# A seventeenth batch at the seam of two halves, and a PSUM bank for each product of the last batch

**Profile.** How to read it: one execution, slowest core, us unless ns; L and a number is a source line. 1 busy time by engine, 2 the same in 40 slices (tenths; PEclk the granted TensorE clock), 3 DMA queues, 4 the chain that set the end, 5 groups by cost and what they waited for, 6 DMA issues and landing times.

```text
span 1337.3 us, 23580 instructions
## 1 busy us (share of the span) xinstructions
PE 1235.7 (92%) x7408; PEld 1108.7 (83%) x7408; DVE 963.4 (72%) x2275; ACT 728.0 (54%) x1449; POOL 598.1 (45%) x583
## 2 busy tenths in 40 slices
PE   3589999999999998569999999999999999999976
PEld 2468888888888887458999999999899999999965
DVE  3788888888888885378577667766876686678641
ACT  5755566656655531256565555565655565556431
POOL 2565555556565543244345334534453444345310
PEclk9799999999999999789999999999999999999997
DMA  6422333432322311332011111110111011101000
GB/s 226 126 71 87 98 96 111 126 89 86 86 86 86 100 43 48 128 111 91 28 41 64 32 36 58 47 47 31 63 47 47 31 63 47 47 31 64 1 17 31
DMA packets 42683, 92.64 MB, mean 69 GB/s; under 512 B 4752, under 2 KB 22288, under 8 KB 42640
## 3 DMA queue, kind: packets, MB, share of 16 engines
q1 hardware_dynamic: 42640, 92.11, 21.8%
HBM read 62.67 MB, written 16.78 MB: 59 GB/s over the span
## 4 chain that ended last, share of the span: by engine, by line
PE 41%; DVE 10%; issue 4%; ACT 2%; POOL 0%; DVEq 0%; DMA 0%; POOLq 0%; ACTq 0%
PE ps_t L1561 6%; PE ps_f L84 6%; PE ps_f L86 6%; PE ps_f L85 6%; PE ps_o L84 3%; PE ps_o L86 3%; PE ps_o L85 3%; DVE neg_row_max L1382 3%; PE ps_s L84 3%; PE ps_s L85 3%; PE ps_s L86 3%; DVE probs_t_lo L1396 2%; DVE bn L1348 1%; DVE x L1404 1%; DVE y_t_lo L1409 1%
## 5 line engine op out<-in xcount | busy, mean ns | idle before, releaser
L1155 POOL TENSOR_SCALAR probs<-probs,row_inv,tanh_gates 128x1024 f32<-128x1024 f32 x128 | 153.7, 1201 | 228.9 <-DVE row_inv L1389 223.8
L1243 ACT ACTIVATE probs_t_hi<-ps_t 128x512 fp32r<-128x512 f32 x256 | 138.6, 595 | 119.1 <-PE ps_t L1561 119.0
L1382 DVE TENSOR_REDUCE neg_row_max<-ps_s 128x1 f32<-128x1024 f32 x128 | 155.6, 1216 | 61.6 <-PE ps_s L86 61.3
L1234 ACT ACTIVATE probs<-ps_s,neg_row_max 128x1024 f32<-128x1024 f32 x128 | 143.3, 1120 | 58.8 <-DVE neg_row_max L1382 58.8
L1396 DVE TENSOR_TENSOR probs_t_lo<-ps_t,probs_t_hi 128x512 fp32r<-128x512 f32 x256 | 163.9, 682 | 9.8 <-ACT probs_t_hi L1243 9.7
L84 PE MATMUL ps_o<-probs_t_hi,v_t_lo 128*128 128x256 f32 x512 | 152.7, 298 | 4.0 <-DVE x L1404 4.0
L1561 PEld LDWEIGHTS ps_t<-ident,probs 128*128 128x128 f32 x1024 | 116.8, 140 | 44.3 <-POOL probs L1155 16.8
L1561 PE MATMUL ps_t<-ident,probs 128*128 128x128 f32 x1024 | 138.1, 276 | 15.3 <-DVE probs_t_lo L1396 8.3
L86 PE MATMUL ps_o<-probs_t_hi,v_t_hi 128*128 128x256 f32 x512 | 145.5, 284 | 0.0
L85 PE MATMUL ps_o<-probs_t_lo,v_t_hi 128*128 128x256 f32 x512 | 145.4, 284 | 0.0
L84 PE MATMUL ps_f<-a_w_hi,y_t_lo 128*128 128x384 f32 x384 | 134.4, 350 | 3.8 <-ACT ps_f L1277 1.7
(11 more groups left out here) (213 smaller groups left out, 3277.6 us busy)
## 6 DMA issues: line engine op xcount, KB each, us to landing
x_ln<-in_x SPq DMA_DIRECT2D x16, 512.0 KB, 3.5
ctx<-in_ctx SPq DMA_DIRECT2D x16, 512.0 KB, 5.2
x_res<-in_x SPq DMA_DIRECT2D x16, 512.0 KB, 6.2
x_dram<-x SPq DMA_DIRECT2D x16, 512.0 KB, 5.3
x2in<-x_dram SPq DMA_DIRECT2D x16, 512.0 KB, 3.2
ctx_stage<-in_ctx SPq DMA_DIRECT2D x16, 512.0 KB, 4.1
ctx_stage<-in_ctx_t SPq DMA_DIRECT2D x16, 512.0 KB, 3.7
out<-z SPq DMA_DIRECT2D x16, 512.0 KB, 2.7
```

Source lines behind the costliest of these rows:

```text
L1155: nc.gpsimd.tensor_scalar(pr[n % 2][:, :], pr[n % 2][:, :], rinv[:, n:n + 1], tg[:, 0:1], ALU.mult, ALU.mult).then_inc(prob_r, 1)
L1234: nc.scalar.activation(pr[n % 2][:, :], ps_s[n % 2][:, :], ACT.Exp, bias=nmx[:, n:n + 1], accum_out=rsum[:, n:n + 1]).then_inc(exp_r, 1)
L1243: nc.scalar.activation(pth[g % 2][:, 4 * h:4 * h + 4, (n % GT) * P:(n % GT + 1) * P], ps_t[h][:, :].rearrange("p (k t) -> p k t", t=P), AC ...
L1382: nc.vector.tensor_reduce(nmx[:, n:n + 1], ps_s[n % 2][:, :], AX.X, ALU.max, negate=True).then_inc(max_r, 1)
```

**Starting point.**

| what | value |
| --- | --- |
| median of 3 runs | 1338.82 us (1338.69 to 1342.55) |
| profiled execution | 1339.07 us |
| its span | 1337.3 us |
| TensorE matmuls busy | 1235.7 us, 92% of the span |
| VectorE busy | 963.4 us, 72% |
| ScalarE busy | 728.0 us, 54% |
| GpSimd busy | 598.1 us, 45% |
| mean granted TensorE clock | 0.971 of full speed |

**Computes.**

```python
    x = x + tanh(g_xattn[0]) * autocorrelation(layernorm(x), ctx, ctx)       # FFT along the rows, top 9 lags
    x = x + tanh(g_ffn[0])   * routed_lora_ffn(layernorm(x), W0, b0, ...)    # W0, router and 8 experts of rank 16
    x = x + tanh(g_xattn[1]) * attention(ctx, layernorm(x), ctx)
    x = x + tanh(g_ffn[1])   * clamped_lora_ffn(layernorm(x), W1, b1, ...)

    # attention(k, q, v), for each batch: 1024 x 1024 scores over 128 rows
    scores = einsum('bcn,bcm->bnm', k, q) / sqrt(128)
    out    = einsum('bnm,bcm->bcn', softmax(scores), v)

    # clamped_lora_ffn
    z = x @ W.T + b
    u = einsum('bsd,edr->ebsr', x, A)
    m = einsum('ebsr,ero,e->bso', u, B, p_scores)
    out = z + minimum(0.5 * norm(z) / (norm(m) + 1e-6), 1.0) * m             # norms over a row
```

**Change tried.** The first half's pipeline runs its loading and splitting stage for one more batch, number 16, which is batch 0 of the second half: x2 of batch 0 is loaded instead of x, ctx of batch 0 again, and the layer norm's scale gets the factor that the scores need. The split tiles, the identity, the gates and the tile x2 move to a `Shared` object that outlives the first block. The second half drops its own preparation of batch 0. The first half no longer waits for the last store of x2; waits on `x2_out` stand where the second half needs the stores. In the second half's end, chunks 1 and 2 of z and the two halves of m of the last batch get banks of `ps_s`, chunk 1 is multiplied before u is transposed, the order of work on VectorE and ScalarE is changed, and the last sum and store are cut in two halves.

```diff
+class Shared:
+    def __init__(self, nc):
+        self.ctx = ExitStack()
+        self.ident = self.ctx.enter_context(nc.sbuf_tensor("ident", [P, P], FP))
+        self.tg = self.ctx.enter_context(nc.sbuf_tensor("tanh_gates", [P, 4], FP))
...
+        self.x2_out = self.ctx.enter_context(nc.semaphore("x2_out"))
...
+        def ahead(b):
+            return not isinstance(b, int) or 0 <= b <= B
...
-                sp.dma_start(c[:, :], ctx_in[b]).then_inc(c_in, 16)
+                sp.dma_start(c[:, :], ctx_in[0 if at(b, B) else b]).then_inc(c_in, 16)
...
-                sp.dma_start(xq[:, :], x[b]).then_inc(xq_in, 16)
+                if at(b, B):
+                    sp.wait_ge(x2_out, 16)
+                sp.dma_start(xq[:, :], x2_dram[0] if at(b, B) else x[b]).then_inc(xq_in, 16)
...
             store(B - 1)
-            sp.wait_ge(x2_out, 16 * B)
...
+                scale = float(L) if at(b, B) else 1.0
+                chx.add(nc.gpsimd.tensor_scalar(rs0[:, :], xssq[:, :], scale / D, scale * LN_EPS,
+                                                ALU.mult, ALU.add))
...
             def period(b, s):                       # GpSimd
-                if has(b + 2):
+                if ahead(b + 2):
                     x_mean(b + 2)
                     c_low(b + 2)
                     x_rstd(b + 2)
                 if has(b - 1):
                     x1_bias(b - 1)
                 if has(b):
                     z_half(b, 0)
-                if has(b + 2):
+                if ahead(b + 2):
                     q_low(b + 2)
                 if has(b):
                     z_half(b, 1)
...
             def period(b, s):                       # ScalarE
-                if has(b + 2):
+                if ahead(b + 2):
                     x_sum(b + 2)
                     c_high(b + 2)
                     x_squares(b + 2)
...
 # second half
+        def last(b):
+            return isinstance(b, int) and b == B - 1
+        def z_bank(b, n):
+            return ps_f if n == 0 or not last(b) else ps_s[0][:, cols(n - 1)]
+        def m_bank(b, h):
+            return ps_s[1][:, cols(h)] if last(b) else ps_f[:, :]
...
         def _(sp):
-            sp.dma_start(x2[0][:, :], x2_dram[0]).then_inc(x2_in[0], 16)
-            sp.dma_start(c[:, :], ctx_in[0]).then_inc(c_in, 16)
-            sp.dma_start(ident[:, :], consts[:, IDENT, :]).then_inc(const_in, 16)
...
+            sp.dma_start(c[:, :].rearrange("p (k c) -> p k c", c=P), ctx_t[0]).then_inc(ct_in, 16)
             for n in range(2):
                 sp.dma_start(stage[n][:, :], SPLITS[n][0]).then_inc(stage_in[n], 16)
+            sp.wait_ge(x2_out, 16 * (B - 1))
+            for s in range(2):
+                sp.dma_start(x2[s][:, :], x2_dram[s]).then_inc(x2_in[s], 16)
...
-            store(B - 1)
+            for h in range(2):
+                sp.wait_ge(out_r, B + h)
+                sp.dma_start(out[B - 1][:, cols(h)], z[:, cols(h)]).then_inc(out_done, 16)
...
-            rstd_x2(0)                              # GpSimd
-            c_low(0, 0)
-            q_low(0, 0)
-            pool.wait_ge(tanh_done, 1)
             normalise(0, 0)
...
-            c_high(0, 0)                            # ScalarE
-            q_high(0, 0)
...
             z_squares(B - 2, 1)
+            y_high(B - 1)
             z_squares(B - 2, 2)
-            y_high(B - 1)
             u_out(B - 1)
             u_high(B - 1)
+            z_squares(B - 1, 0)
+            z_squares(B - 1, 1)
             m_out(B - 1, 0)
             m_out(B - 1, 1)
-            for n in range(CHUNKS):
-                z_squares(B - 1, n)
+            z_squares(B - 1, 2)
...
-            x2_stats(0, 0, 0)                       # VectorE
-            ln_x2(0, 0)
...
             residual(B - 1, 1, 3)
+            x3_stats(B - 1, 1)
+            ln_x3(B - 1, 1, True)
             add_x3(B - 2, 0, 0)
             add_x3(B - 2, 0, 1)
             add_bias(B - 2, 2)
-            x3_stats(B - 1, 1)
-            ln_x3(B - 1, 1, True)
+            y_low(B - 1)
             add_x3(B - 2, 0, 2)
-            y_low(B - 1)
             add_clamped_m(B - 2)
...
             def m_product(b, h):                    # TensorE
                 if h == 0:
                     pe.wait_ge(ut_lo, b + 1)
+                    if last(b):
+                        pe.wait_ge(exp_r, TILES * B)
-                else:
+                elif not last(b):
                     pe.wait_ge(sq_m, 2 * b + 1)
...
             uz_product(B - 1, 0, range(KT))
+            uz_product(B - 1, 1, range(KT))
             u_transpose(B - 1)
             m_product(B - 1, 0)
             m_product(B - 1, 1)
-            uz_product(B - 1, 1, range(KT))
             uz_product(B - 1, 2, range(KT))
```

More of the change, by code:

```diff
@@ L79, in end, with close @@
         assert self.n == self.per, (self.n, self.per)
+class Shared:
[3 more added lines that the diff above has]
+        self.tg = self.ctx.enter_context(nc.sbuf_tensor("tanh_gates", [P, 4], FP))
+        self.ch = self.ctx.enter_context(nc.sbuf_tensor("ctx_hi", [P, D], FR))
+        self.cl = self.ctx.enter_context(nc.sbuf_tensor("ctx_lo", [P, D], FR))
+        self.qh = self.ctx.enter_context(nc.sbuf_tensor("q_hi", [P, D], FR))
+        self.ql = self.ctx.enter_context(nc.sbuf_tensor("q_lo", [P, D], FR))
+        self.x2 = self.ctx.enter_context(nc.sbuf_tensor("x2", [P, D], FP))
+        self.x2_out = self.ctx.enter_context(nc.semaphore("x2_out"))
+    def close(self):
+        self.ctx.close()
 def exact3(nc, out, stat, mov, start, stop):
@@ L108, in correlation_and_routed_ffn @@
         fh, fl = sb("f_hi", [P, N_SPLIT, P], FR), sb("f_lo", [P, N_SPLIT, P], FR)
-        cst = sb("cst", [P, N_CONST - N_SPLIT, P])
+        cst, ident = sb("cst", [P, IDENT - N_SPLIT, P]), sh.ident
         not_first = sb("not_first", [P, 1])
-        c, ch, cl = sb("ctx", [P, D]), sb("ctx_hi", [P, D], FR), sb("ctx_lo", [P, D], FR)
+        c, ch, cl = sb("ctx", [P, D]), sh.ch, sh.cl
         xq, xr = sb("x_ln", [P, D]), sb("x_res", [P, D])
-        qh, ql = sb("q_hi", [P, D], FR), sb("q_lo", [P, D], FR)
+        qh, ql = sh.qh, sh.ql
         vr = [sb(f"v_re_{s}", [P, D]) for s in range(2)]
@@ L122, in correlation_and_routed_ffn @@
         y = zr
-        x1, x2 = sb("x1", [P, D]), sb("x2", [P, D])
+        x1, x2 = sb("x1", [P, D]), sh.x2
         yh, yl = sb("ln_x1_t_hi", [P, KT, P], FR), sb("ln_x1_t_lo", [P, KT, P], FR)
@@ L131, in correlation_and_routed_ffn @@
         onehot = sb("onehot", [P, E, NR])
-        gates, tg = sb("gates", [P, 2]), sb("tanh_gates", [P, 2])
+        gates, tg = sb("gates", [P, 4]), sh.tg
         pows = sb("pows", [P, 1])
@@ L288, in period @@
                                  consts[:, 0:N_SPLIT, :]).then_inc(consts_in, 16)
-                    sp.dma_start(cst[:, :, :], consts[:, N_SPLIT:N_CONST, :]).then_inc(consts_in, 16)
-                    sp.dma_start(gates[:, 0:1], g_x[0:1].partition_broadcast(P)).then_inc(gates_in, 16)
-                    sp.dma_start(gates[:, 1:2], g_f[0:1].partition_broadcast(P)).then_inc(gates_in, 16)
+                    sp.dma_start(cst[:, :, :], consts[:, N_SPLIT:IDENT, :]).then_inc(consts_in, 16)
+                    sp.dma_start(ident[:, :], consts[:, IDENT, :]).then_inc(consts_in, 16)
+                    for layer in range(2):
+                        sp.dma_start(gates[:, 2 * layer:2 * layer + 1],
+                                     g_x[layer:layer + 1].partition_broadcast(P)).then_inc(gates_in, 16)
+                        sp.dma_start(gates[:, 2 * layer + 1:2 * layer + 2],
+                                     g_f[layer:layer + 1].partition_broadcast(P)).then_inc(gates_in, 16)
                     load_stages(range(0, 1))
@@ L494, in period @@
                 if at(b, -2):
-                    act.wait_ge(consts_in, 32)
+                    act.wait_ge(consts_in, 48)
                     nc.scalar.activation(fh[:, :, :], kc[:, 0:N_SPLIT * P].rearrange("p (n f) -> p n f", f=P),
@@ L507, in period @@
                 if at(b, -2):
-                    act.wait_ge(gates_in, 32)
+                    act.wait_ge(gates_in, 64)
                     nc.scalar.activation(tg[:, :], gates[:, :], ACT.Tanh).then_inc(tanh_done, 1)
-                if has(b + 2):
+                if ahead(b + 2):
                     x_ln(b + 2)
@@ L844, in weights_back @@
                     for g in blocks(h):
-                        ins = nc.tensor.transpose(ps_b[:, blk(g)], c1[:, blk(g)], cst[:, IDENT - N_SPLIT, :])
+                        ins = nc.tensor.transpose(ps_b[:, blk(g)], c1[:, blk(g)], ident[:, :])
                     ins.then_inc(wt_mm, 1)
@@ L873, in transpose_y @@
                         ins = nc.tensor.transpose((ps_h, ps_t)[h][:, blk(k)], y[:, blk(4 * h + k)],
-                                                  cst[:, IDENT - N_SPLIT, :])
+                                                  ident[:, :])
                     ins.then_inc(yt_mm, 1)
@@ L895, in transpose_h @@
```

(68 more changed lines are left out.)

20 lines of the change are left out of this document (5 added, 15 removed).

**Estimate beforehand.** The prediction took TensorE as nearly always busy, standing still or waiting on other engines only at the seam and the end. Its terms, -13.8 - 1.2 + 1 - 12 = -26 us, gave 1313 us, range 1307 to 1319.5.

**Effect.** New time over old: 0.974, so faster.

The changed kernel takes 1305.04 us (1303.79 to 1305.66) against 1338.76 us (1337.0 to 1342.55): a ratio of 0.974, 95% interval 0.9727 to 0.9752, so the median is 33.7 us less.

A forecast was written before the change was run, and what follows sets the result against it.

The forecast's parts named there:

- The seam: Between the halves: the chain of store landing, loads, layer norm and splits leaves TensorE's path, 1.3 us stays: -13.8 us.
- the first scores: Start of the second half: first score products, at the lower clock after the pause before, come faster by about 1.2 us.
- The 17th batch: First half, period 14: 5 to 6 us more ScalarE and 5 us more GpSimd work, mostly hidden in idle time: +1 us.
- The end: Kernel's end, 34.0 us between two VectorE adds: -10.6 us with 31 of 72 matmuls at lower clock, -15 at full; taken -12.
- The rival: Batch 16's work ahead of batches 14 and 15, and loads crowding the second half's start, outweigh gains: about 1344 us; slower 0.02.

**Why the prediction had the direction right and the size wrong.**

The change made the kernel 33.7 us faster, and the main cause is that two stretches in which TensorE waited got shorter: at the seam the time from the first half's last matmul to the first scores fell from 15.4 to 1.9 us, and in the kernel's end the time behind the last residual add fell from 46.2 to 29.5 us, because most waits there went and, with them, every stretch at half clock. The seam with the new first loads alone made the kernel 16.9 us faster (ratio to the time before 0.9874, 0.9844 to 0.9904), the end alone 14.6 us (ratio 0.9891, 0.9865 to 0.9916).

The forecast was 26 us less, and the two traces differ by 34.5 (the medians by 33.7), so 8.5 us were missed: 4.7 in the end, 2.3 ahead of the first store of x2, 0.9 in the charge for the 17th batch, 0.5 in the first scores and 0.4 in the rest of the second half, less 0.25 at the seam's pause. With the end alone put right the sum would have been 1308.3 us, inside the range of 1307 to 1319.5; it took the smaller misses, all but one on the same side, to carry the time below it.

**The seam, forecast at -13.8 us and -1.2 us for the first scores: right.** The trace gives -13.55 and -1.7 us. The chain of the last store's landing, loads, layer norm and splits left the path as a whole. What stays is TensorE's 1.53 us for the change of blocks.

**The 17th batch, charged with +1 us: too much.** From the first store of x2 to the first half's last matmul it is 430.0 against 429.9 us, a difference that two traces with the 17th batch and six without it bear out. GpSimd's first sum of period 14 came 2.3 us late and lost its idle time of 4.12 us, but TensorE's end of the half didn't move.

**The end, forecast at -12 us: the term that was mis-sized.** It measured -16.7 us. The forecast counted the matmuls rightly (72 of z and u, 6 of m) but took a time between two cases: 31 of the 72 at 0.32 us, as before (-10.6), or all at 0.17 us (-15). The better case came, and a little more: from the end of TensorE's products for the batch before to the last add of z it took 34.0 us before and 18.0 after, so -16.1, and the halved last sum and store gave another 0.6. The forecast treated the clock as a property of the stretch that might or might not come back. The runs show that it fell at two places, each behind pauses of TensorE, and the change clears both:

- A pause of 4.0 us ahead of the last transposes. Behind it the granted clock was 0.50, the transposes took 2.0 us and most of chunk 0's products 0.32 us each. With only the order of work on VectorE and ScalarE changed, so that the layer norm of the last batch comes earlier, the pause was gone, the transposes took 1.1 us, chunk 0 ran at 1.00, and the end got 7.4 us shorter. With the order left as it was and the pause filled with 24 matmuls whose result is never read, the kernel got 2.5 us faster (ratio 0.9981, 0.9969 to 0.9993) and chunk 0 ran at 1.00. That run moves no useful work, so what it gains is the clock.
- The short products of u and m behind chunk 0, with pauses of 0.93, 0.84, 1.41 and 1.41 us; all but the 0.84 are waits for the one shared bank. With the pause ahead of the transposes gone but the bank still shared, the clock fell here all the same, at the end of the first m product and so behind the first two pauses, and stood at 0.50 through the first part of chunk 1. With separate banks and the order of products that they allow, without the earlier layer norm, the clock was 1.00 through chunk 1, m and chunk 2, and the end got 8.6 us shorter. Here only the pause of 0.84 us is left. Banks and order were not run apart, and this stretch was not filled with other matmuls, so that the pauses lower the clock here too is argued, not shown.

The two parts' 7.4 and 8.6 us, with 0.6 us for the halved last sum and store, make 16.6 of the 16.7 us; single executions of the same end differ by up to 2 us, so a sum this close is partly luck. In both runs with the whole new end the clock stayed at 1.00 from the last transposes to the last product, and TensorE's longest pause there is 1.57 us.

The Trainium skill, "TensorE: Matmul & The Clock Gate", section "Loop structure matters more than you think", says that the loop nest decides whether matmuls keep the full clock. The traces agree: the same 72 products ran partly at 0.50 in the kernel before and wholly at 1.00 in the changed one, by what stood between them. The same page of the Trainium skill, section "A second HAM failure mode: psum-queue depth-cycling", tells of a kernel whose clock swings because TensorE idles briefly but often between groups of matmuls. The u and m products over one shared bank look like such a stretch: the clock fell to 0.50 behind pauses of 0.93 and 0.84 us. Here three of the four pauses came from sharing one bank, and they were gone with separate banks.

**The first loads, not in the forecast at all: about -2 us in the traces, not settled by time.** The profiled execution issued its first store of x2 2.3 us earlier (109.5 against 111.8). The change cuts the first transfer of constants and puts three small transfers more ahead of the weights. With these loads alone the first store stood at 110.6 us and the first power on GpSimd (the root of the first layer norm) took 0.58 instead of 1.09 us, but the time's ratio of 0.9988 (0.9975 to 1.0001) doesn't settle it. Eight traces put the first store at 111.0 to 114.0 us with the old loads and 109.5 to 110.7 us with the new ones. Some of the 2.3 us is scatter of single executions; how much stays open.

**The rival, about 1344 us through extra work ahead of batches 14 and 15 and crowded loads: did not come.** From the first probabilities to the last residual add the second half takes 727.4 us against 727.8.

**What to carry to other kernels.**

A pause of TensorE can cost its own length and then half clock behind it, so price both: here a pause of 4.0 us was followed by some 18 products at 0.32 instead of 0.17 us, while one of 1.57 us in the changed kernel left the clock at 1.00. At a seam between two programs, the first operands of the second can be made by the first one's pipeline at nearly no cost when its last periods have idle engines, and the wait for the last store can stand where its data is needed. In the end of a kernel, where no other batch is left to overlap with, give each product a bank of its own and put the chain that feeds TensorE ahead of the sums that don't.

**What was not expected of the hardware.**

- Adding 24 useless matmuls to a kernel whose TensorE is busy 92% of the span made it 2.5 us faster.
- The clock fell without any single long pause. With the 4.0 us pause gone and the bank still shared, TensorE had pauses of 0.93 and 0.84 us with one transpose between them, and in the first m product behind them the granted clock went from 1.00 to 0.50; behind two more pauses of 1.41 us the next 15 or so products of 128x384 still took 0.32 us.
- The same power on GpSimd, 128x1, took 1.09 us in all five traces with the old first loads and 0.58 us in all three with the new ones. In the kernel before, VectorE's product of 128x1024 (13.87 to 14.61 us) runs during it (13.56 to 14.65); in the changed kernel it begins after it (14.32 against 13.61). Whether that is the cause was not tried.
